# Grouped convolution of k and v with blocks of pixels as the held operand of the matmul

## The chip, the cores and the metric

The kernel runs on one core of one Trainium2 chip. The time is that of one execution in device microseconds; "the median" is over the timed runs. The engines are TensorE (PE, and PEld for its weight loads), VectorE (DVE), ScalarE (ACT), GpSimd (POOL) and SyncE (SP), which here issues all transfers. A matmul holds one operand of 128 x 128 in the array (the weight load) and moves the other one through it, column by column.

## What is computed

Two layers on x of 8 x 256 x 64 x 64, each with a group norm ahead and x added behind. The first is a linear attention over 64 heads of 8 channels, of which 32 come from a grouped convolution; the second is a 3 x 3 convolution in rounded numbers. The part that the change touches, cut from the reference:

```python
qkv = _conv2d(x, w_qkv)                               # 1 x 1, 768 channels
agg = _conv2d(qkv, w_dw, groups=3 * td, pad=2)        # 5 x 5, each channel by itself
agg = _conv2d(agg, w_pw, groups=3 * HEADS)            # 1 x 1 within groups of 8
ms = jnp.concatenate([qkv, agg], axis=1)
ms = ms.reshape(B, -1, 3 * DIM, H * W).transpose(0, 1, 3, 2)
q, k, v = jnp.split(ms, 3, axis=-1)
q, k = jax.nn.relu(q), jax.nn.relu(k)
v = jnp.pad(v, ((0, 0), (0, 0), (0, 0), (0, 1)), constant_values=1.0)
kv = jnp.einsum('bgnd,bgne->bgde', k, v)              # sum over all pixels n
out = jnp.einsum('bgnd,bgde->bgne', q, kv)
out = out[..., :-1] / (out[..., -1:] + EPS)
```

## The kernel before

Three stages follow one another, each a block of its own that all engines enter together. `phase_direct` makes q, k and v of the first 32 heads and stores qkv in HBM as grids; `phase_conv` makes k, v and q of the other 32 heads and sums k by v; `phase_out` finishes the attention and runs the second layer. Only `phase_conv` is changed.

An image is cut into 16 x 16 blocks of 4 x 4 pixels. A grid (17 x 17, with the border) holds for each of 128 rows (8 channels x 16 places in a block) the values of one kind of one head. The 5 x 5 kernel reaches over four blocks at most, so depthwise and pointwise convolution together are four matmuls of 128 x 128 at the shifts (dy, dx) of 0 and 1. All numbers are split into two f16 parts; `matmul_pairs` (lines 116 to 118) sums high by high, low by high and high by low.

`phase_conv` runs over 16 pairs of heads (`heads`, a loop of two heads on each engine) and within a head over four pairs of images `m`. Each engine's order is written out by hand; semaphores (`Signal`) join them. For one head TensorE does:

- `conv("k", m)` for the four pairs, `conv("v", m)` for the four pairs: 12 matmuls each, the convolution kernels `W5` held, 512 pixels of the grid `P` moved (rows of 16 out of 17);
- then for each pair: `transpose` of k and of v (8 each, line 1077, since the sum needs the pixels on the partitions), `conv("q", m)`, and `sum_kv(m)` (12 matmuls, lines 1093 to 1095) into a bank of its own.

ACT takes the high part of each convolution out of the bank (lines 977 and 986), DVE the low part (1009, 1013, 1016) into `KV16` or `Q16`. The transposes read `KV16`; ACT copies transposed k into `KT` (995), DVE transposed v into `VT` (1041). DVE also makes the sums per head from the result (1025 to 1030). SP loads kernels and grids one head ahead (931, 935) and stores q (943). POOL does nothing in this stage but to set `VT` to one at the start.

Of the kernel before, what the change touches and what calls it, by code (L numbers as in the profile page):

```python
# [22 lines left out]
C, S = 256, 64  # L23
NPIX = S * S
HEADS = 32
# [847 lines left out]
def phase_conv(nc, K):  # L873


    NB, bank, R = K.NB, K.bank, K.R
    PAIRS = NB // 2
    KIND = {"k": 0, "v": 1, "q": 2}
    with ExitStack() as st:
# [9 lines left out]

# [3 lines left out]
        KV16 = {k: sb(f"{k}16", [128, PAIRS, 2, 2 * NBLK], f16) for k in "kv"}  # L893
        KT = [sb(f"KT{i}", [128, 8, 128], f16) for i in range(2)]
        VT = [sb(f"VT{i}", [128, 8, 130], f16) for i in range(2)]
        MS = sb("MS", [128, 2, 128], f32)


        loads = NB + BLK
        p_in = [{k: signal(f"p_in_{k}{i}", loads, 16) for k in KIND} for i in range(2)]  # L900
        q_stored = [signal(f"q_stored{i}", NB, 16) for i in range(2)]
        zeroed = signal("zeroed", 2)
        c_full, c_high, c_done = (signal(n, 3 * PAIRS) for n in ("c_full", "c_high", "c_done"))
        tk_full, tv_full, kt_done, vt_done = (signal(n, PAIRS) for n in ("tk_full", "tv_full", "kt_done", "vt_done"))
        kv_full, ms_done, kv_read, r_done = (signal(n, PAIRS) for n in ("kv_full", "ms_done", "kv_read", "r_done"))
        ORDER = [("k", m) for m in range(PAIRS)] + [("v", m) for m in range(PAIRS)] + [("q", m) for m in range(PAIRS)]
        STEP = {key: i for i, key in enumerate(ORDER)}


        def bank_of(kind, m):  # L910
            return {"tk": 3 + m % 2, "tv": 5 + m % 2, "kv": 7}.get(kind, STEP.get((kind, m), 0) % 3)

        def ps(key):
            return bank[bank_of(*key)]

        def heads(e, body):
            with e.Fori(0, HEADS // 2) as hp:
                for odd in range(2):
                    body(e, hp, odd, 2 * hp + odd)

        with nc.Block() as block:
            @block.sync
            def _(sp):
                def load(odd, h, kind, former=True):
                    if former:

                        sp.wait_ge(c_full.sem, c_full.at(h - 2, STEP[kind, PAIRS - 1]))
                    group = KIND[kind] * HEADS + h
                    sig = p_in[odd][kind].sem
                    for a in range(BLK):  # L930
                        sp.dma_start(W5[odd][kind][a * 32:(a + 1) * 32, :],
                                     dview(K.kern5, group * (32 * 2 * EROW) + (BLK - 1 - a) * 4 * D,
                                           (2 * EROW, 32), (EHALF, 4), (1, TW // 2))).then_inc(sig, 16)
                    for b in range(NB):
                        sp.dma_start(P[odd][kind][:, b, :],
                                     dview(K.grids, group * (D * POS * 2 * GRID) + b * (6 * 128 * POS * 2 * GRID),
                                           (2 * GRID, POS), (POS * 2 * GRID, D), (1, 2 * GRID))).then_inc(sig, 16)

                def store(odd, h):
                    for b in range(NB):  # L940
                        if b % 2 == 0:
                            sp.wait_ge(c_done.sem, c_done.at(h, STEP["q", b // 2]))
# [4 lines left out]
                def body(sp, odd, h):  # L947
                    for kind in KIND:
                        load(1 - odd, h + 1, kind)
                    store(odd, h)  # L950

                for kind in KIND:
                    load(0, 0, kind, former=False)
# [3 lines left out]
                body(sp, 0, HEADS - 2)  # L957
                store(1, HEADS - 1)
# [9 lines left out]

            @block.scalar
            def _(act):  # L970
                def body(act, hp, odd, h):
                    def high(kind, m):
                        act.wait_ge(c_full.sem, c_full.at(h, STEP[kind, m]))
                        if kind == "q":
                            if m == 0:
                                act.wait_ge(q_stored[odd].sem, q_stored[odd].at(hp, -1))
                            act.activation(view(Q16[odd], 2 * m * 2 * NBLK, (2 * NBLK, 2), (1, NBLK)),  # L977
                                           view(ps((kind, m)), 0, (NBLK, 2), (1, NBLK)), ACT.Relu)\
                                .then_inc(c_high.sem, 1)
                        else:  # L980

                            if kind == "k":
                                act.wait_ge(tk_full.sem, tk_full.at(h, m - PAIRS))
                            else:
                                act.wait_ge(tv_full.sem, tv_full.at(h, m - PAIRS))
                            act.activation(KV16[kind][:, m, 0, :], ps((kind, m))[:],  # L986
                                           ACT.Relu if kind == "k" else ACT.Copy).then_inc(c_high.sem, 1)

                    for kind in "kv":
                        for m in range(PAIRS):  # L990
                            high(kind, m)
# [754 lines left out]
```

## Time and profile before

| | us |
|---|---|
| median of 3 timed runs | 3477.22 (3474.72 to 3482.58) |
| profiled execution, first to last instruction | 3504.9 |
| TensorE busy | 3247.5 (93%) |
| DVE busy | 1982.0 (57%) |
| ACT busy | 1250.3 (36%) |
| POOL busy | 704.9 (20%) |

The profile's page gives no other time for the profiled execution than its span. It is 0.8% above the median of the timed runs. Busy shares are averages over three stages with different limits. A matmul's record reaches from its start to a modelled end, and the next one starts before it, so sums of records say more than the time that passed.

### The profile page before, as it was taken

To read this page: it belongs to the slowest core of one execution; us is meant where nothing else is said; L and a number is where in the kernel's file an instruction comes from. 1 tells how busy PE (TensorE), PEld (TensorE's weight loads), DVE (VectorE), ACT (ScalarE), POOL (GpSimd) and SP (SyncE) were. 2 spreads that over 40 slices of the span, in tenths; PEclk is the share of its full clock that TensorE was granted. 3 is DMA by queue.
4 is the path that set the end of the run, shared out by engine and by line. 5 is a ranking of instruction groups with operands and counts; after the bars stand their busy time and mean duration, and the time that the engine had idled before them with its cause. 6 is when DMAs were issued, how large, how long until landed. Compare 5 with 4: busy or idle time off the path is not lost. (4 is left out here: it accounts for less than half of the span.)

```text
span 3504.9 us, 64640 instructions
## 1 busy us (share of the span) xinstructions
PE 3247.5 (93%) x22288; PEld 1820.3 (52%) x22288; DVE 1982.0 (57%) x3683; ACT 1250.3 (36%) x2065; POOL 704.9 (20%) x592
## 2 busy tenths in 40 slices
PE   3888999899989997999999999999997899999999
PEld 1556655556656663555555555555544454545554
DVE  6766766666667653333333333333337877777873
ACT  3636465554647452222222222222222222222210
POOL 5122221313041211000000000000005444434340
PEclk8999999999999998999999999999996999999999
DMA  6888887888877876555455554555433343333331
GB/s 181 165 203 132 215 149 172 169 169 170 163 172 136 186 133 170 147 139 140 131 134 139 139 138 131 139 139 141 129 95 133 97 138 128 126 123 110 120 132 67
DMA packets 505726, 502.92 MB, mean 143 GB/s; under 512 B 32048, under 2 KB 412080, under 8 KB 505520
## 3 DMA queue, kind: packets, MB, share of 16 engines
q1 hardware_dynamic: 505520, 500.14, 58.7%
q8 instruction: 134, 2.20, 0.3%
q14 instruction: 72, 0.59, 0.1%
HBM read 277.06 MB, written 222.95 MB: 143 GB/s over the span
## 5 line engine op out<-in xcount | busy, mean ns | idle before, releaser
L1648 PE MATMUL bank<-o_XQ,o_w 128*128 128x512 f16 x2304 | 521.9, 385 | 9.0 <-issue 5.0
L1648 PEld LDWEIGHTS bank<-o_XQ,o_w 128*128 128x128 f16 x2304 | 226.2, 99 | 282.3 <-issue 20.8
L529 DVE TENSOR_TENSOR d_G<-bank,d_G 128x512 f16<-128x512 f32 x384 | 262.3, 686 | 171.3 <-ACT d_G L386 166.1
L116 PE MATMUL bank<-d_XH,d_wqh 128*128 128x512 f16 x768 | 300.7, 392 | 42.1 <-DVE d_G L529 24.1
L386 ACT ACTIVATE d_G<-bank 128x512 f16<-128x512 f32 x384 | 233.0, 609 | 218.6 <-PE bank L118 218.3
L117 PE MATMUL bank<-d_XH,d_wql 128*128 128x512 f16 x768 | 300.5, 391 | 0.0
L118 PE MATMUL bank<-d_XL,d_wqh 128*128 128x512 f16 x768 | 299.8, 390 | 0.0
L1261 POOL MEMSET o_XQ<- 128x8712 f16 x2 | 17.1, 8562 | 1277.1 <-issue 1277.1
L1013 DVE SCALAR_TENSOR_TENSOR c_k<-bank,c_k 128x512 f16<-128x512 f32 x128 | 88.6, 692 | 271.3 <-ACT c_k L986 271.3
L1009 DVE SCALAR_TENSOR_TENSOR c_Q<-bank,c_Q 128x512 f16<-128x512 f32 x128 | 88.5, 692 | 263.8 <-ACT c_Q L977 263.8
L334 POOL TENSOR_TENSOR d_qhl<-d_qf,d_qhl 128x512 f16<-128x512 f32 x128 | 145.5, 1159 | 454.0 <-ACT d_qhl L418 454.0
L1016 DVE TENSOR_TENSOR c_v<-bank,c_v 128x512 f16<-128x512 f32 x128 | 88.5, 692 | 261.9 <-ACT c_v L986 261.9
L116 PE MATMUL bank<-c_Pk,c_W5k 128*128 128x512 f16 x512 | 201.3, 393 | 15.8 <-DMA c_Pk<-grids 15.8
L1278 POOL TENSOR_TENSOR o_qhl<-o_qf,o_qhl 128x512 f16<-128x512 f32 x128 | 146.5, 1165 | 288.3 <-ACT o_qhl L1343 288.3
L1336 ACT ACTIVATE o_rdx<-o_rden 128x1024 f32<-128x1024 f32 x64 | 67.6, 1057 | 374.5 <-DVE o_rden L1478 374.5
L117 PE MATMUL bank<-c_Pk,c_W5k 128*128 128x512 f16 x512 | 201.1, 393 | 0.0
L118 PE MATMUL bank<-c_Pk,c_W5k 128*128 128x512 f16 x512 | 201.0, 393 | 0.0
L116 PE MATMUL bank<-c_Pv,c_W5v 128*128 128x512 f16 x512 | 200.6, 392 | 0.0
L116 PE MATMUL bank<-c_Pq,c_W5q 128*128 128x512 f16 x512 | 200.5, 392 | 0.0
L118 PE MATMUL bank<-c_Pv,c_W5v 128*128 128x512 f16 x512 | 200.5, 392 | 0.0
L118 PE MATMUL bank<-c_Pq,c_W5q 128*128 128x512 f16 x512 | 200.5, 392 | 0.0
L117 PE MATMUL bank<-c_Pq,c_W5q 128*128 128x512 f16 x512 | 200.4, 392 | 0.0
(179 smaller groups left out, 7077.9 us busy)
## 6 DMA issues: line engine op xcount, KB each, us to landing
grids<-d_G SPq DMA_DIRECT2D x96, 1156.0 KB, 16.8
c_Pk<-grids SPq DMA_DIRECT2D x256, 144.5 KB, 2.8
c_Pv<-grids SPq DMA_DIRECT2D x256, 144.5 KB, 2.8
c_Pq<-grids SPq DMA_DIRECT2D x256, 144.5 KB, 2.8
d_X<-xp SPq DMA_DIRECT2D x32, 1024.0 KB, 14.6
d_XR<-xp SPq DMA_DIRECT2D x64, 512.0 KB, 4.5
x1a<-d_XR SPq DMA_DIRECT2D x64, 512.0 KB, 5.5
qconv<-c_Q SPq DMA_DIRECT2D x256, 128.0 KB, 2.3
```

What stands on the lines that cost most here:

```text
L116: nc.tensor.matmul(out, wh, mh, start=start, stop=False)
L117: nc.tensor.matmul(out, wl, mh, start=False, stop=False)
L118: return nc.tensor.matmul(out, wh, ml, start=False, stop=stop)
L334: pool.tensor_tensor(A["qhl"][n % 2][:, t, 1, :], A["qf"][n % 2][:, t, :], A["qhl"][n % 2][:, t, 0, :], ALU.subtract).then_inc(ql_done.sem, 1)
L386: act.activation(view(G[T % 3], grid_offset(n), (GRID, 2), (GW, 16), (1, 16)), view(ps(("p", T, n)), 0, (256, 2), (16, 16), (1, 16)), ACT. ...
L529: nc.vector.tensor_tensor(view(G[T % 3], off + PART, *dims), view(ps(("p", T, n)), 0, (256, 2), (16, 16), (1, 16)), view(G[T % 3], off, *d ...
L1009: ins = nc.vector.scalar_tensor_tensor(view(Q16[odd], (2 * m * 2 + 1) * NBLK, *dims), view(ps((kind, m)), 0, (NBLK, 2), (1, NBLK)), 0.0, v ...
L1013: ins = nc.vector.scalar_tensor_tensor(KV16["k"][:, m, 1, :], ps((kind, m))[:], 0.0, KV16["k"][:, m, 0, :], ALU.max, ALU.subtract)
L1016: ins = nc.vector.tensor_tensor(KV16["v"][:, m, 1, :], ps((kind, m))[:], KV16["v"][:, m, 0, :], ALU.subtract)
L1278: pool.tensor_tensor(A["qhl"][n % 2][:, t, 1, :], A["qf"][n % 2][:, t, :], A["qhl"][n % 2][:, t, 0, :], ALU.subtract).then_inc(ql_done.sem, 1)
L1336: act.activation(view(A["rdx"][n % 2], 0, (D, 128), (1, D)), view(A["rden"][n % 2], 0, (1, 128), (0, D)), ACT.Copy).then_inc(rx_done.sem, 1)
L1648: ins = nc.tensor.matmul(ps(("c", i))[:], w1[:, tap * 2 + kt, mt * 128:(mt + 1) * 128], view(XQ[par], kt * PADW * PADW + (8 * n + tap // 3 ...
```

## The change

The convolutions of k and v swap their operands: 128 pixels of the grid are held, and the 128 columns of the convolution kernel are moved through. The result has the pixels on the partitions, as the sum needs it, so the transposes and their two copies are dropped. As 128 pixels have to lie in a row to be held, two copies of each grid (for dx = 0 and 1) in rows of 16 blocks are made within the core, `X`: those of k by ACT, those of v by POOL, for the next head while this one is worked on. ACT and DVE write high and low parts directly into `KT` and `VT`. The order on TensorE is now by pairs (k, v, q, sum), banks come two to a kind, kernels and grids have signals of their own, the grids of k and v are loaded two heads ahead, and the last two heads stand behind the loop instead of in it.

```diff
+        SHIFTED = GW * BLOCKS
+        X = [{k: sb(f"X{k}{i}", [128, NB, 2, 2, SHIFTED], f16) for k in "kv"} for i in range(2)]
...
+        def heads(e, body):
+            with e.Fori(0, HEADS // 2 - 1) as hp:
+                for odd in range(2):
+                    body(e, hp, odd, 2 * hp + odd, True)
+            for odd in range(2):
+                body(e, HEADS // 2 - 1, odd, HEADS - 2 + odd, odd == 0)
+
+        def rows_of_blocks(kind, odd, m, dx):
+
+            raw = view(P[odd][kind], 2 * m * 2 * GRID + dx, (GRID, 4), (GW, GW), (1, BLOCKS))
+            return view(X[odd][kind], (2 * m * 4 + dx) * SHIFTED, (2 * SHIFTED, 4), (BLOCKS, GW), (1, BLOCKS)), raw
...
+                def body(sp, odd, h, following=True, further=True):
+                    if following:
+                        for kind in KIND:
+                            load_kernels(1 - odd, h + 1, kind)
+                        load_grids(1 - odd, h + 1, "q")
+                    if further:
+                        for kind in "kv":
+                            load_grids(odd, h + 2, kind)
+                    store(odd, h)
...
+                def lay_dense(odd, use, former, h):
+                    pool.wait_ge(p_in[odd]["v"].sem, p_in[odd]["v"].at(use, NB - 1))
+                    pool.wait_ge(full["v"].sem, full["v"].at(former, PAIRS - 1))
+                    pool.wait_ge(gated.sem, gated.at(h, -1))
+                    pool.tensor_tensor(gate[:, 1:2], gate[:, 0:1], gate[:, 0:1], ALU.add).then_inc(gated.sem, 1)
+                    for m in range(PAIRS):
+                        for dx in range(2):
+                            dst, raw = rows_of_blocks("v", odd, m, dx)
+                            pool.tensor_copy(dst, raw).then_inc(dense["v"].sem, 1)
...
+                    for m in range(PAIRS):
+                        split_k(m)
+                        split_v(m)
+                        split_q(m)
+                        if following:
+                            lay_dense(1 - odd, hp + odd, h - 1, m)
...
+                    def conv_blocks(kind, m):
 
                         if m == 0:
-                            pe.wait_ge(p_in[odd][kind].sem, p_in[odd][kind].at(hp, loads - 1))
...
+                            pe.wait_ge(w_in[odd][kind].sem, w_in[odd][kind].at(hp, BLK - 1))
+                        pe.wait_ge(dense[kind].sem, dense[kind].at(h, 2 * m + 1))
+                        pe.wait_ge(done[kind].sem, done[kind].at(h, m - 2))
+                        for u in range(4):
+                            img, s = u // 2, u % 2
+                            for i, (dy, dx) in enumerate(SHIFTS):
+                                x = [view(X[odd][kind], ((2 * (2 * m + img) + part) * 2 + dx) * SHIFTED
+                                          + (8 * s + dy) * BLOCKS, (1, 128)) for part in range(2)]
+                                ins = matmul_pairs(nc, ps(kind, m)[:, u * 128:(u + 1) * 128], x, kernels(kind, dy, dx),
+                                                   i == 0, i == 3)
+                        ins.then_inc(full[kind].sem, 1)
...
-                    for kind in "kv":
-                        for m in range(PAIRS):
-                            conv(kind, m)
                     for m in range(PAIRS):
-                        transpose("k", m)
-                        transpose("v", m)
-                        conv("q", m)
+                        conv_blocks("k", m)
+                        conv_blocks("v", m)
+                        conv_channels("q", m)
                         sum_kv(m)
```

On TensorE, before, behind the last convolution of v of a head, where the first pair's transposes stand (`c_k` and `c_v` are `KV16`, `id` the unit matrix):

```order
L118 MATMUL bank<-c_Pv,c_W5v 128x512
L1070 ISA
L1077 MATMUL bank<-id,c_k 128x128 x8
L1077 MATMUL bank<-id,c_v 128x128 x8
L1056 REGISTER_ALU
L116 MATMUL bank<-c_Pq,c_W5q 128x512
```

The same engine now, where one pair's sum ends and the next pair begins (`c_Xk` is the copy that is held):

```order
L1139 MATMUL bank<-c_VT,c_KT 128x129
L1103 REGISTER_ALU
L1104 REGISTER_ALU
L116 MATMUL bank<-c_W5k,c_Xk 128x128
L117 MATMUL bank<-c_W5k,c_Xk 128x128
L118 MATMUL bank<-c_W5k,c_Xk 128x128
```

The transposes are gone, and in place of 12 matmuls of 512 columns for k there follow 48 of 128 columns, as many for v. On ACT a pair of images before (high part of q behind the copy of transposed k):

```order
L995 ACTIVATE c_KT<-bank 128x1024
L973 REGISTER_ALU
L976 ISA
L977 ACTIVATE c_Q<-bank 128x2x256
L994 REGISTER_ALU
```

and a pair now, in the loop:

```order
L1022 ACTIVATE c_KT<-bank 128x512
L1026 ACTIVATE c_VT<-bank 128x4x128
L1033 ACTIVATE c_Q<-bank 128x2x256
L1016 ACTIVATE c_Xk<-c_Pk 128x4x272 x2
L1021 REGISTER_ALU
```

The two copies of 4 x 272 elements stand behind the three evictions of the pair. SP's first transfers of the stage, before:

```order
L931 DMA c_W5k<-kern 32x4x256 x4
L935 DMA c_Pk<-grids 128x1x578 x8
L931 DMA c_W5v<-kern 32x4x256 x4
L935 DMA c_Pv<-grids 128x1x578 x8
L931 DMA c_W5q<-kern 32x4x256 x4
L935 DMA c_Pq<-grids 128x1x578 x8
```

and now:

```order
L945 DMA c_Pk<-grids 128x1x578 x8
L933 DMA c_W5k<-kern 32x4x256 x4
L945 DMA c_Pv<-grids 128x1x578 x8
L933 DMA c_W5v<-kern 32x4x256 x4
L945 DMA c_Pq<-grids 128x1x578 x8
L933 DMA c_W5q<-kern 32x4x256 x4
L945 DMA c_Pk<-grids 128x1x578 x8
L945 DMA c_Pv<-grids 128x1x578 x8
```

The grids moved ahead of the kernels of their kind, and the grids of k and v of the second head follow at once.

## Rows read from the trace of the kernel before

**Rows 1.** Cores: span and mean granted clock of TensorE.

```profile
core 0: 3504.9 us, clock 0.965
```

**Rows 2.** Windows: length, busy us (records) of PE, PEld, DVE, ACT, POOL; clock, DMA, GB/s.

```profile
1600.00:2400.00 800.00, 800.00 (x5174) 409.34 (x5173) 298.31 (x565) 225.63 (x325) 0.00 (x0) 1.00 0.52 137
```

**Rows 3.** Waits, 1600 to 2400: who waited for whom, us, times, longest.

```profile
ACT c_k L986 <- PE bank L118: 194.6, 83, 2.9
```

**Rows 4.** TensorE in order of time, first k and first v: start, us.

```profile
2500.02 0.39 PE L116 MATMUL bank<-c_Pk,c_W5k 128*128 128x512 f16 x1
...
2511.05 0.39 PE L116 MATMUL bank<-c_Pv,c_W5v 128*128 128x512 f16 x1
```

**Rows 5.** TensorE in order of time, one pair's sum and the transposes.

```profile
2052.93 0.22 PE L1093 MATMUL bank<-c_VT,c_KT 128*128 128x129 f16 x1
...
2053.61 0.61 PE L1077 MATMUL bank<-id,c_k 128*128 128x128 f16 x8
...
2054.50 0.39 PE L116 MATMUL bank<-c_Pq,c_W5q 128*128 128x512 f16 x1
```

**Rows 6.** Stretches of the first stage with small matmuls, columns as above.

```profile
106.10:121.40 15.30, 13.64 (x227) 12.85 (x228) 11.54 (x26) 12.09 (x23) 0.00 (x0) 1.00 1.10 285
112.00:115.20 3.20, 3.19 (x56) 3.15 (x56) 2.23 (x4) 2.53 (x6) 0.00 (x0) 1.00 1.02 399
```

**Rows 7.** TensorE in order of time in that stretch.

```profile
112.02 0.22 PE L760 MATMUL bank<-d_TV,d_qhl 128*128 128x129 f16 x1 [0.71 <-DVE d_TV L540]
...
114.27 1.06 PE L744 MATMUL bank<-id,d_G 128*128 128x128 f16 x16
```

**Rows 8.** TensorE's weight loads in order of time.

```profile
2052.93 0.10 PEld L1094 LDWEIGHTS bank<-c_VT,c_KT 128*128 128x128 f16 x1
2052.98 0.10 PEld L1095 LDWEIGHTS bank<-c_VT,c_KT 128*128 128x128 f16 x1
```

**Rows 9.** Groups by line, 1600 to 2400: busy us, mean ns, idle before.

```profile
L995 ACT ACTIVATE c_KT<-bank 128x1024 f16<-128x1024 f16 x80 | 81.8, 1022 | 31.4 <-PE bank L1077 31.4
...
L1013 DVE SCALAR_TENSOR_TENSOR c_k<-bank,c_k 128x512 f16<-128x512 f32 x83 | 57.4, 692 | 165.0 <-ACT c_k L986 165.0
...
L1041 DVE COPY c_VT<-bank 128x1024 f16<-128x1024 f16 x80 | 54.4, 680 | 0.0
...
L986 ACT ACTIVATE c_k<-bank 128x512 f16<-128x512 f32 x83 | 49.6, 597 | 194.6 <-PE bank L118 194.6
```

**Rows 10.** Groups by line over the whole span.

```profile
L1270 POOL TENSOR_TENSOR o_QS<-o_QD 128x512 f32<-128x512 f16 x128 | 150.8, 1207 | 5.1 <-DMA o_QD<-qconv 5.1
...
L1336 ACT ACTIVATE o_rdx<-o_rden 128x1024 f32<-128x1024 f32 x64 | 67.6, 1057 | 374.5 <-DVE o_rden L1478 374.5
...
L320 POOL MEMSET d_TV<- 128x1040 f16 x2 | 1.9, 982 | 0.0
```

**Rows 11.** DMA queues, 1600 to 2400: packets, MB, share (all queues).

```profile
q1 hardware_dynamic: 128968, 109.64, 52.0%
```

**Rows 12.** DMA queues in the first stage, 400 to 1200.

```profile
q8 instruction: 54, 0.88, 0.5%
```

**Rows 13.** Waits of TensorE, 400 to 1200.

```profile
PE bank L744 <- issue: 8.4, 5, 2.2
```

**Rows 14.** TensorE in order of time at the last stage's jump back.

```profile
2930.19 0.83 PE L1648 MATMUL bank<-o_XQ,o_w 128*128 128x512 f16 x3 [0.20 <-issue]
2933.38 4.82 PE L1648 MATMUL bank<-o_XQ,o_w 128*128 128x512 f16 x15 [2.36 <-issue]
```

**Rows 15.** The stretch behind it: length, PE busy, granted clock, DMA share.

```profile
2933.40:2936.60 3.20, 3.20 (x9) 0.55 0.16 58
```

**Rows 16.** All engines in order of time at the stage's start.

```profile
1345.38 3.05 SPq L931 DMA_DIRECT2D c_W5k<-kern  x4
...
1348.48 5.08 SPq L935 DMA_DIRECT2D c_Pk<-grids  x8
...
1355.82 0.61 PE L116 MATMUL bank<-c_Pk,c_W5k 128*128 128x512 f16 x1 [15.84 <-DMA c_Pk<-grids]
```

More of the change, by code:

```diff
@@ L878, in phase_conv @@
     KIND = {"k": 0, "v": 1, "q": 2}
+    BLOCKS = S // BLK
+    SHIFTS = ((0, 0), (0, 1), (1, 0), (1, 1))
     with ExitStack() as st:
@@ L892, in phase_conv @@
         Q16 = [sb(f"Q16{i}", [128, NB, 2, NBLK], f16) for i in range(2)]
-        KV16 = {k: sb(f"{k}16", [128, PAIRS, 2, 2 * NBLK], f16) for k in "kv"}
-        KT = [sb(f"KT{i}", [128, 8, 128], f16) for i in range(2)]
-        VT = [sb(f"VT{i}", [128, 8, 130], f16) for i in range(2)]
+        KT = [sb(f"KT{i}", [128, 2, 4, 128], f16) for i in range(2)]
+        VT = [sb(f"VT{i}", [128, 2, 4, 130], f16) for i in range(2)]
+        gate = sb("gate", [128, 2], f32)
         MS = sb("MS", [128, 2, 128], f32)
-        loads = NB + BLK
@@ L910, in bank_of @@
[L910 to L914, printed above, removed]
+        zeroed = signal("zeroed", 3)
+        gated = signal("gated", 1)
+        dense = {k: signal(f"{k}_dense", 2 * PAIRS) for k in "kv"}
+        full = {k: signal(f"{k}_full", PAIRS) for k in KIND}
+        high = {k: signal(f"{k}_high", PAIRS) for k in KIND}
+        done = {k: signal(f"{k}_done", PAIRS) for k in KIND}
@@ L923, in _, with load_kernels, load_grids @@
             def _(sp):
[L924 to L929, printed above, removed]
+                def load_kernels(odd, h, kind, again=True):
+                    if again:
+                        sp.wait_ge(full[kind].sem, full[kind].at(h - 2, PAIRS - 1))
                     for a in range(BLK):
                         sp.dma_start(W5[odd][kind][a * 32:(a + 1) * 32, :],
-                                     dview(K.kern5, group * (32 * 2 * EROW) + (BLK - 1 - a) * 4 * D,
-                                           (2 * EROW, 32), (EHALF, 4), (1, TW // 2))).then_inc(sig, 16)
+                                     dview(K.kern5, (KIND[kind] * HEADS + h) * (32 * 2 * EROW) + (BLK - 1 - a) * 4 * D,
+                                           (2 * EROW, 32), (EHALF, 4), (1, TW // 2))).then_inc(w_in[odd][kind].sem, 16)
+                def load_grids(odd, h, kind, again=True):
+                    if not again:
+                        pass
+                    elif kind == "q":
+                        sp.wait_ge(full["q"].sem, full["q"].at(h - 2, PAIRS - 1))
+                    else:
+                        sp.wait_ge(dense[kind].sem, dense[kind].at(h - 2, 2 * PAIRS - 1))
                     for b in range(NB):
                         sp.dma_start(P[odd][kind][:, b, :],
-                                     dview(K.grids, group * (D * POS * 2 * GRID) + b * (6 * 128 * POS * 2 * GRID),
-                                           (2 * GRID, POS), (POS * 2 * GRID, D), (1, 2 * GRID))).then_inc(sig, 16)
+                                     dview(K.grids, (KIND[kind] * HEADS + h) * (D * POS * 2 * GRID)
+                                           + b * (6 * 128 * POS * 2 * GRID),
+                                           (2 * GRID, POS), (POS * 2 * GRID, D), (1, 2 * GRID)))                            .then_inc(p_in[odd][kind].sem, 16)
                 def store(odd, h):
```

185 lines of the change are left out of this document (87 added, 98 removed).

## The prediction, made before the changed kernel was run

> **What bounds the kernel now.** I read the span first, then a table of stages, then the waits, then the order of time on TensorE. The span is 3504.9 us [rows 1], 27.7 us (0.8%) above the 3477.2 us median of the timed runs. The change is confined to one stage, and TensorE's clock was granted in full there, so I take the us worked out from the profiled execution off the median unscaled. In 800 us in the middle of the convolution stage TensorE is busy for 800.00 us at a granted clock of 1.00, DVE for 298 us, ACT for 226 us, POOL not at all, and the DMA engines at 0.52 [rows 2]. ACT waits for TensorE's convolutions, DVE for ACT [rows 3, 9]; nobody keeps TensorE waiting. So in this stage a microsecond less of TensorE is a microsecond less of time, as long as the other engines keep up.
>
> A busy sum is of no use for the price of a matmul, as a record lasts 0.39 us while the next one starts 0.23 us later. The price is the distance of starts. 48 matmuls of 512 columns lie between the first k and the first v convolution of a head: (2511.05 - 2500.02) / 48 = 0.2298 us each [rows 4]. The 12 of a pair's sum of k and v take 2053.61 - 2052.93 = 0.68 us (0.0567 each), and the 16 transposes behind them (8 of k, 8 of v) 2054.50 - 2053.61 = 0.89 us (0.0556 each) [rows 5]. A head has four pairs of images, and a pair costs 36 x 0.2298 + 0.89 + 0.68 = 9.84 us, a head 39.4 us; 32 heads make 128 pairs.
>
> **TensorE, part by part.** Removed per pair: 16 transposes, 0.89 us, and 24 matmuls of 512 columns for k and v, 5.52 us. Added: 2 x 48 = 96 matmuls of 128 columns, each with a weight load of its own. The products are the same; only which operand is held has been swapped. Unchanged: 12 matmuls of q (2.76 us) and the 12 sums (0.68 us).
>
> So everything hangs on the price of a 128-column matmul with its own load, in runs of 96, and the trace has shorter runs of the kind. Two groups of sums with the 16 transposes of f16 blocks between them, in the first stage: from 112.02 to 114.27, that is 12 + 16 + 12 = 40 matmuls in 2.25 us, 0.0563 us each [rows 7]; over 56 in a row 3.19 us, 0.0570 each [rows 6]. The loads last 0.10 us but start 0.05 to 0.06 us apart [rows 8], so they overlap with each other and with the matmuls. I take 0.0563 (block held, 128 columns moved, result in f32: the nearest row), with the bounds 0.0556 (transposes) and 0.0570.
>
> 96 x 0.0563 = 5.40 us. A pair then costs 5.40 + 2.76 + 0.68 = 8.84 us instead of 9.84: 1.00 us less, **128 us** over 128 pairs (by the bounds 119 to 137).
>
> Here a page of the Trainium skill speaks against the change. TensorE: Matmul & The Clock Gate, section "Back-to-back issue gap", gives for a sustained stream of weight load and matmul about 81 ns at 128 columns. By that figure the 96 would be an estimated 7.8 us and the kernel some 200 us slower. This trace differs: 57 ns over 56 matmuls, and 227 of them in 15.3 us with the waits for DVE included [rows 6].
>
> **The other engines.** ACT loses the copy of transposed k (1022 ns a pair) and DVE that of v (680 ns) [rows 9]. ACT gains two copies per pair of 4 x 272 = 1088 f16 elements. No row shows one; the nearest is a copy of 1024 f32 within SBUF at 1057 ns, so about 1.1 us [rows 10]. ACT per pair: 3 x 0.60 + 2.2 = 4.0 us of 8.84. The copies stand behind the pair's three evictions, so what is queued behind them is the next pair's first eviction, whose matmuls end 2.7 us into that pair; a delay reaches TensorE only from about 3.5 us a copy. POOL gets eight copies per head, each between 1.0 us (a memset of 1040 f16: 982 ns) and 2.6 us (1207 ns for 512 elements, scaled to 1088) [rows 10]: at most 20.5 us of a head's 35.4, and a head ahead of their use. I take 1.8 us. DVE comes to about 3.0 us per pair. The eviction of v and its remainder (0.60 + 0.69 us and two handoffs) lie beside q's convolution of 2.76 us, ahead of the sums that wait for them. All of this costs nothing while the price holds.
>
> SP issues as many transfers per head as before, 44, at 5.08 / 8 = 0.635 us [rows 16]: 28 us of 35.4. The loads of k and v now run two heads ahead, and the DMA share rises by a tenth to about 0.58.
>
> **The start.** Now: first load issued at 1345.38, first matmul 1355.82 [rows 16]. Afterwards the grids of k come first; they land at about 1352.7, two ACT copies and the kernels of k (1355.3) let TensorE begin as before. Then the v grids (issued until 1358.4, landed 1360.6) need two POOL copies, until about 1364.4, while TensorE is through with its first 48 at about 1359.6. q waits for its kernels, which now come behind its grids, until about 1370.8. Pair 0 ends at about 1374.3 instead of 1364.6: with the slow clock of the start, which both kernels pay, some **9 us** (5 to 14).
>
> **Feeding the instructions.** The loop of two heads grows from 512 matmuls and loads each to 960 and 960. During the convolution stage the trace moves no instructions at all [rows 11], so the old loop stays within the core. The loops of the other stages are longer and are fetched again in each pass (54 packets in 800 us) [rows 12]. There TensorE stops once per pass in the middle of a group without a wait, 8.4 us in five passes, 1.7 us each [rows 13]; and at the jump back of the last stage it stops for 0.20 + 2.36 us [rows 14] and then runs at a granted clock of 0.55 for 3.2 us [rows 15], which costs some 1.6 us more. Whether the new loop still fits I can't read from any row. Bounds: nothing (as the old loop), and 4.1 us in each of 15 passes, 62 us. I take 0.6 x 1.7 = 1.0 us a pass, **15 us**, since a dense stream of small matmuls is what the rows of 1.7 us show.
>
> On this the Trainium skill has a rule (Runtime: NRT & Kernel Launch, "Instruction fetch mechanics"): TensorE holds 2048 instructions, in blocks of 256, and a taken branch to a block that is not held waits for its transfer. That the loops of the other stages are fetched and the present one isn't agrees with it [rows 11, 12]. By it the new loop of 1945 instructions would lie just under the limit, or just over it with what is fetched ahead.
>
> **Sum:** 128 - 9 - 15 = 104 us less. 3477 - 104 = **3373 us** (the profiled execution: about 3401).
>
> **Rivals.**
> A. The jump back stalls as in the last stage: the loop doesn't fit, TensorE stops 2.5 us at each pass, and the clock falls. 15 x 4.1 = 62 us instead of 15: 128 - 9 - 62 = 57, 3420 us. For it: the two loops that are longer do it [rows 12 to 15]. Against: ahead of the jump stand the q matmuls and sums, 3.4 us of work that may cover it, and the first stage shows only 1.7 us a pass.
> B. Slower than before: in runs of 96 the weight loads no longer hide. The longest run in the trace is 56, and what waited ahead of it may have carried it. If each load's 0.10 us (97 ns) [rows 8] were paid, a pair would take 96 x 0.097 + 12 x 0.097 + 2.76 = 13.2 us, 3.4 more than now: 3477 + 435 + 24 = 3936 us. The point from which it decides: 104 / (128 x 96) = 8.5 ns above 56.3, so at 65 ns a matmul the gain is gone. Against: 227 in 15.3 us are 60 ns of busy time each, on a stretch where DVE is the brake [rows 6]; at 60 ns the time would be 3418 us, still in the range. The page of the Trainium skill on TensorE named above ("Back-to-back issue gap") stands for this rival; its 81 ns would make an estimated 3714 us.
> C. POOL's copies become the bound: only from 35.4 / 8 = 4.4 us a copy, 1.7 times the dearest row. At 5.5 us a head takes 44 us, and the kernel 3373 + 32 x 8.6 = 3648 us.
>
> That the change doesn't do what it says is excluded: the built order has the transposes gone and the 96 in their place.
>
> **How the numbers follow.** Forecast 0.69 (3345 to 3400 by the bounds of its terms), A 0.19, B 0.07, C 0.03, no measurable difference by several small losses 0.02. Low end: 3477 - (137 - 5) = 3345. High end: the dear price, start and jump together, 119 - 14 - 62 = 43, that is 3434. Within these lie the forecast and nearly all of A. Faster by more than 0.2% (7 us, about what a measurement of this kernel can tell from no change) 0.89, within 0.03, slower 0.08.
>
> **What would show it.** Starts of the 128-column matmuls of c_Xk 56 ns apart over a whole run of 48, and 35.4 us from head to head; no wait of TensorE for c_Xv but at the start, there some 5 us; ACT copies near 1.1 us, POOL's between 1.0 and 2.6; in the queue for instructions either nothing (the jump is free) or some eight packets per pass, with a stop of TensorE near the first matmul of an even head. Wrong it would be by a distance of starts above 60 ns, by a granted clock below 1.00 in the middle of the stage, or by TensorE waiting for c_X in every pair.

## The result and the profile after

| | before | after |
|---|---|---|
| median of the timed runs, same chip | 3479.9 us (3474.72 to 3485.47) | 3396.39 us (3393.56 to 3408.56) |
| ratio, 95% interval | | 0.9766 (0.9745 to 0.9787) |
| profiled execution, span | 3504.9 us | 3396.9 us |
| convolution stage, first load issued to the last matmul of a sum | 1272.8 us | 1202.3 us |
| from there to the end | 886.7 us | 874.6 us |

The kernel became 83.5 us faster: inside the range, 23 us above the forecast of 3373. The spans of the two profiled executions differ by more, 108.0 us. Of this, 25.4 us lie ahead of the stage that was changed: it began at 1345.38 before and at 1319.96 after. In the executions profiled for this study, all with the same first stage, it began anywhere from 1317.6 to 1358.5, so that share is not the change's. What is left is 70.5 us in the convolution stage and 12.1 us behind it, together 82.6, which fits the medians.

Windows of the kernel after, columns as in [rows 2], which the first row answers to:

```profile
1600.00:2400.00 800.00, 773.02 (x10349) 633.61 (x10348) 267.15 (x518) 327.12 (x432) 184.63 (x196) 0.98 0.56 147
1400.00:1414.00 14.00, 11.79 (x143) 8.73 (x140) 5.49 (x11) 6.57 (x9) 0.00 (x0) 0.99 0.68 183
1414.10:1418.10 4.00, 4.00 (x46) 4.00 (x47) 0.00 (x0) 0.00 (x0) 0.00 (x0) 0.62 0.69 187
1418.10:1425.00 6.90, 6.90 (x90) 5.30 (x88) 1.82 (x3) 2.26 (x4) 4.43 (x6) 1.00 0.67 185
1787.20:1790.00 2.80, 2.80 (x51) 2.80 (x52) 0.00 (x0) 0.00 (x0) 2.80 (x3) 1.00 0.48 123
```

TensorE is no longer busy throughout: 773 of 800 us, at a mean granted clock of 0.98 instead of 1.00. The other rows show where this comes from. Just ahead of 1414.10 the engine idles, and the 4 us behind that run at 0.62; then it is 1.00 again. The last row is one of the few such places where the clock held.

TensorE in order of time, after: the second pair's begin, a jump back of the loop, and the next v:

```profile
1350.03 0.22 PE L116 MATMUL bank<-c_W5k,c_Xk 128*128 128x128 f16 x1
...
1358.83 0.22 PE L116 MATMUL bank<-c_W5k,c_Xk 128*128 128x128 f16 x1
...
1414.10 0.29 PE L116 MATMUL bank<-c_W5k,c_Xk 128*128 128x128 f16 x1 [2.31 <-ACT c_Xk L1016]
1414.18 0.31 PE L117 MATMUL bank<-c_W5k,c_Xk 128*128 128x128 f16 x1
1414.28 0.31 PE L118 MATMUL bank<-c_W5k,c_Xk 128*128 128x128 f16 x1
...
1417.16 0.23 PE L118 MATMUL bank<-c_W5k,c_Xk 128*128 128x128 f16 x1
1417.23 0.22 PE L116 MATMUL bank<-c_W5k,c_Xk 128*128 128x128 f16 x1
...
1418.23 0.22 PE L116 MATMUL bank<-c_W5v,c_Xv 128*128 128x128 f16 x1
...
1787.17 0.23 PE L116 MATMUL bank<-c_W5k,c_Xk 128*128 128x128 f16 x1 [2.11 <-ACT c_Xk L1016]
...
1789.86 0.22 PE L116 MATMUL bank<-c_W5v,c_Xv 128*128 128x128 f16 x1
```

A pair takes 1358.83 - 1350.03 = 8.80 us. The first matmul of a head that stands behind the jump back comes 2.31 us late; then matmuls start 0.107 us apart, half of full speed, until 1417.2, and 0.056 apart from there. So 48 of them take 4.13 us instead of 2.69, as at 1787.17. The loop has 14 jumps back, and there are 14 such stops, 2.0 to 3.0 us each, 34.8 us in all; behind 11 of them the slow start adds 1.3 to 1.6 us, 16.8 us in all. That is some 52 of the stage's 1202 us.

Waits of TensorE and ACT in the whole span, after (us, times, longest):

```profile
ACT c_KT L1022 <- PE bank L118: 156.1, 126, 5.4
PE bank L116 <- ACT c_Xk L1016: 31.8, 13, 2.8
PE bank L116 <- issue: 3.0, 1, 3.0
```

The profile puts 13 of the 14 stops down to ACT's copies, and one to "issue". The first label is doubtful: ACT is ahead of TensorE, whose convolutions it waits for in 126 cases, and the same copies are waited for at the odd heads, where no stop stands.

Groups by line, after, and the instruction queue from 1450 to 2400 (packets, MB, share):

```profile
L116 PE MATMUL bank<-c_W5v,c_Xv 128*128 128x128 f16 x2048 | 351.9, 220 | 2.9 <-DMA c_W5v<-kern 2.9
...
L1016 ACT ACTIVATE c_Xk<-c_Pk 128x1088 f16<-128x1088 f16 x256 | 268.6, 1101 | 20.8 <-DMA c_Pk<-grids 20.8
L999 POOL COPY c_Xv<-c_Pv 128x1088 f16<-128x1088 f16 x256 | 266.9, 1093 | 0.0
```

```profile
q8 instruction: 116, 1.90, 0.8%
```

The copies cost 1.10 us on ACT and 1.09 on POOL, and TensorE waits for v nowhere but at the start. The queue for instructions was empty in this stage before [rows 11]; now 116 packets of 16 KB pass in 950 us, 9.1 in each pass of 74.4 us.

### The profile page after: what moved, and what is told of

It reads as the page before. It is cut to its first block and busy times, and to the rows that moved or that the text cites. A ratio compares the mean times of both kernels' runs of the same rounds, so it can differ in the third digit from the quotient of the medians.

```text
span 3396.9 us, 78161 instructions
## 1 busy us (share of the span) xinstructions
PE 3122.1 (92%) x29456; PEld 2110.5 (62%) x29456; DVE 1904.5 (56%) x3555; ACT 1377.7 (41%) x2193; POOL 974.8 (29%) x881
## 5 line engine op out<-in xcount | busy, mean ns | idle before, releaser
L116 PE MATMUL bank<-c_W5k,c_Xk 128*128 128x128 f16 x2048 | 367.7, 225 | 50.9 <-ACT c_Xk L1016 31.8
L118 PE MATMUL bank<-c_W5k,c_Xk 128*128 128x128 f16 x2048 | 367.8, 225 | 0.0
L117 PE MATMUL bank<-c_W5k,c_Xk 128*128 128x128 f16 x2048 | 367.8, 225 | 0.0
L116 PE MATMUL bank<-c_W5v,c_Xv 128*128 128x128 f16 x2048 | 351.9, 220 | 2.9 <-DMA c_W5v<-kern 2.9
L117 PE MATMUL bank<-c_W5v,c_Xv 128*128 128x128 f16 x2048 | 351.8, 220 | 0.0
L118 PE MATMUL bank<-c_W5v,c_Xv 128*128 128x128 f16 x2048 | 351.6, 220 | 0.0
L1016 ACT ACTIVATE c_Xk<-c_Pk 128x1088 f16<-128x1088 f16 x256 | 268.6, 1101 | 20.8 <-DMA c_Pk<-grids 20.8
L999 POOL COPY c_Xv<-c_Pv 128x1088 f16<-128x1088 f16 x256 | 266.9, 1093 | 0.0
L1053 DVE SCALAR_TENSOR_TENSOR c_KT<-bank,c_KT 128x512 f16<-128x512 f32 x128 | 88.5, 692 | 273.9 <-ACT c_KT L1022 273.9
L116 PEld LDWEIGHTS bank<-c_W5k,c_Xk 128*128 128x128 f16 x2048 | 206.7, 101 | 53.8 <-issue 53.8
L1059 DVE TENSOR_TENSOR c_VT<-bank,c_VT 128x512 f16<-128x512 f32 x128 | 88.5, 692 | 258.1 <-ACT c_VT L1026 258.1
L341 POOL TENSOR_TENSOR d_XH<-d_X,d_zero 128x512 f16<-128x512 f32 x64 | 80.9, 1264 | 527.2 <-PE bank L118 522.0
```

The costliest lines, as they stand in the source:

```text
L116: nc.tensor.matmul(out, wh, mh, start=start, stop=False)
L117: nc.tensor.matmul(out, wl, mh, start=False, stop=False)
L118: return nc.tensor.matmul(out, wh, ml, start=False, stop=stop)
L999: pool.tensor_copy(dst, raw).then_inc(dense["v"].sem, 1)
L1016: act.activation(dst, raw, ACT.Copy).then_inc(dense["k"].sem, 1)
L1053: nc.vector.scalar_tensor_tensor(view(KT[m % 2], 512, (1, 512)), ps("k", m)[:], 0.0, view(KT[m % 2], 0, (1, 512)), ALU.max, ALU.subtract)\
```

## The experiments

Two theories for the lost 52 us. **Jump**: the loop of 1945 instructions isn't held, the jump back waits for its first packet, and the clock falls in the pause. **Copies**: ACT's copies of k come late at every second head, as the label says. Kernels that were measured together ran on one chip, and the chips differ (before: 3479.9, 3502.65, 3511.15, 3500.51 and 3487.82 us), so ratios and lengths of the stage are compared; times in the expectations are against 3479.9.

### The 32 heads written out on TensorE

```diff
-                heads(pe, body)
+                for hp in range(HEADS // 2):
+                    for odd in range(2):
+                        body(pe, hp, odd, 2 * hp + odd, True)
```

> The changed kernel, with TensorE's 32 heads of the convolution stage written out one after the other instead of a loop of two; the other engines keep their loops. Jump theory: the 14 stops of 2.0 to 3.0 us ahead of every even head (and the slow clock behind them, together some 3.9 us each, 54 us) come from the jump back, behind which instructions have to be fetched; without a jump they are gone: about 3342 us, pairs 8.80 us apart throughout, instructions fetched as before (about 8 packets per two heads). Copy theory (the profile's own label: TensorE waits for ACT's c_Xk): the copies come no earlier, so the stops stay and the time is 3396.

Measured: 3359.04 us (3351.60 to 3365.09), ratio to before 0.9598 (0.9576 to 0.9619). The stage takes 1147.9 us, 54.4 less than with the loop. Windows of this kernel, columns as above, and its instruction queue from 1450 to 2400:

```profile
1600.00:2400.00 800.00, 798.56 (x10879) 652.75 (x10876) 281.15 (x545) 344.09 (x454) 195.14 (x207) 1.00 0.59 154
```

```profile
q8 instruction: 103, 1.69, 0.7%
```

TensorE is busy again for 798.56 of 800 us at 1.00, with ACT's copies as they were: the copies are out, and the label was wrong. It is not the transfer of instructions that costs time either, since these 103 packets came with two stops in all, 1.09 and 0.34 us; it is the jump to one that hasn't come. The count also gives a packet's size: 948 us are 26.9 heads of 972 instructions, so 254 a packet. (The trace has a few more instructions than the counts used here, 977 in a head written out and 1974 in a pass of the loop, by which a packet is 255. The packets counted below come out the same either way.)

### A loop of four heads, after and before

```diff
-                heads(pe, body)
+                with pe.Fori(0, HEADS // 4 - 1) as it:
+                    for j in range(4):
+                        body(pe, 2 * it + j // 2, j % 2, 4 * it + j, True)
+                for h in range(HEADS - 4, HEADS):
+                    body(pe, h // 2, h % 2, h, True)
```

> The changed kernel, with TensorE's loop of the convolution stage four heads long instead of two (seven passes, four heads behind the loop). Jump theory: 6 jumps back instead of 14, 8 x 3.9 = 31 us less: about 3365 us, stops only ahead of every fourth head. Copy theory: a stop at each even head as before, 3396 us.

Measured: ratio 0.9677 (0.9653 to 0.97), stage 1170.0 us, six stops of 1.98 to 3.02 us at the six jumps. Six jumps cost 1170.0 - 1147.9 = 22.1 us, 3.7 each; 14 cost 54.4, 3.9 each.

The same on the kernel before, whose loop of 1062 instructions becomes one of 2124:

> The kernel before, with TensorE's loop four heads long instead of two, nothing else changed (eight passes, 7 jumps back). Jump theory: the loop of 1024 matmuls and loads is now too long to be held, instructions are fetched in each pass and each jump stops TensorE as in the changed kernel: 7 x 3.9 = 27 us more than before, about 3507. If the stops belong to the copies or the new order of loads: no fetch-bound stop, 3480, no difference.

Measured: ratio 1.0037 (1.0021 to 1.0054), the stage 1292.7 us, 19.9 longer. That is 2.8 us for each of the seven jumps, where 3.9 were expected. TensorE in order of time in this kernel, two of the seven jumps, and its instruction queue from 1450 to 2400:

```profile
1841.13 0.40 PE L116 MATMUL bank<-c_Pk,c_W5k 128*128 128x512 f16 x1 [2.30 <-issue]
...
2001.14 0.40 PE L116 MATMUL bank<-c_Pk,c_W5k 128*128 128x512 f16 x1 [2.23 <-issue]
```

```profile
q8 instruction: 59, 0.97, 0.4%
```

A kernel without any dense copies gets such stops too, now labelled "issue", as soon as its loop is long enough: 2.0 to 2.3 us at each of the seven jumps. The granted clock fell behind only two of them (0.57 over 4 us), which is why a jump cost less here. The kernel as a whole lost less than the stage did, as the last stage became 15 us shorter (see below).

### The convolutions of q behind everything else in a head

```diff
                         conv_blocks("k", m)
                         conv_blocks("v", m)
+                        if m >= 1:
+                            sum_kv(m - 1)
+                    conv_channels("q", 0)
+                    sum_kv(PAIRS - 1)
+                    for m in range(1, PAIRS):
                         conv_channels("q", m)
-                        sum_kv(m)
```

ACT's and DVE's orders were changed to match.

> The changed kernel, with q's convolutions of pairs 1 to 3 moved to the end of a head on all engines (the sums a pair later), so that the 36 q matmuls of 512 columns (8.3 us) stand right ahead of the jump instead of 12 of them and 12 sums (3.4 us). Jump theory: TensorE's queue holds work for longer than the fetch takes, so most or all of the 54 us is hidden: 3342 to 3360 us. Copy theory: the copies of c_Xk come no earlier, stops as before, 3396 or more.

Measured: ratio 0.9624 (0.96 to 0.9649), stage 1152.3 us, counted here to the last matmul of q, which now ends it. TensorE in order of time, the two longest of 11 stops, and the queue:

```profile
1789.86 0.23 PE L116 MATMUL bank<-c_W5k,c_Xk 128*128 128x128 f16 x1 [0.99 <-issue]
...
2074.42 0.23 PE L116 MATMUL bank<-c_W5k,c_Xk 128*128 128x128 f16 x1 [0.90 <-issue]
```

```profile
q8 instruction: 120, 1.97, 0.8%
```

The loop is fetched as before, but at 11 of the 14 jumps TensorE stops for 0.15 to 0.99 us and at the others for less, and the granted clock stays at 1.00 behind all of them. Ahead of it now stand 36 matmuls of 512 columns, 8.3 us of work; in the changed kernel it was 3.4 us (12 of them and a sum), and that didn't cover it.

### Where a loop is still held

```diff
-                                ins = matmul_pairs(nc, ps(kind, m)[:, u * 128:(u + 1) * 128], x, kernels(kind, dy, dx),
-                                                   i == 0, i == 3)
+                                w = kernels(kind, dy, dx)
+                                out = ps(kind, m)[:, u * 128:(u + 1) * 128]
+                                if kind in 'v':
+                                    nc.tensor.matmul(out, x[0], w[0], start=i == 0, stop=False)
+                                    ins = nc.tensor.matmul(out, x[0], w[1], start=False, stop=i == 3)
+                                else:
+                                    ins = matmul_pairs(nc, out, x, w, i == 0, i == 3)
```

> Of the three products of each convolution of v, the one of the low part of the pixels with the high part of the kernels is left out, so TensorE's loop of two heads falls from 1945 instructions to 1689 and 16 matmuls of v per pair go: 128 x 16 x 0.0558 = 114 us of the stage. Theory, instructions: if 1689 are held, no packets of instructions in the stage and no stops at even heads, stage 1202 - 114 - 54 = 1034 us; if they are not, packets and 14 stops of 2 to 3 us as in the changed kernel, stage 1088 us. Rival, ACT's copies of k: they come as before, one pair's shorter work makes the waits at even heads longer, no matter what the instruction queue shows: 1088 us or more.

The second kernel has `'kv'` in place of `'v'`.

> The product of the low part of the pixels with the high part of the kernels is left out for k and for v: loop of 1433 instructions, 229 us of work less. Theory, instructions: held (the loop of 1062 of the kernel before is), so no packets and no stops in the stage: 1202 - 229 - 54 = 920 us. SP's 44 issues of 0.635 us are then as long as a head (28 us), so it may come to 930 to 960 with waits for grids in place of stops. If not even this is held, 974 us with 14 stops at even heads. Rival, ACT's copies of k: stops at even heads stay or grow, 974 us or more.

Measured, one execution each: stage 1086.7 us for the loop of 1689, 1082.8 us for that of 1433. The first is nearly the length that was expected with stops, but for another reason. The instruction queue of the loop of 1689, from 1450 to 2400; a wait of TensorE in it; and SP in order of time:

```profile
q8 instruction: 4, 0.07, 0.0%
```

```profile
1638.88 0.40 PE L116 MATMUL bank<-c_Pq,c_W5q 128*128 128x512 f16 x1 [1.21 <-DMA c_Pq<-grids]
```

```profile
1703.72 5.59 SPq L945 DMA_DIRECT2D c_Pk<-grids  x8
1709.51 5.59 SPq L945 DMA_DIRECT2D c_Pv<-grids  x8
1715.36 6.00 SPq L954 DMA_DIRECT2D qconv<-c_Q  x8
1722.09 2.94 SPq L933 DMA_DIRECT2D c_W5k<-kern  x4
1725.25 2.81 SPq L933 DMA_DIRECT2D c_W5v<-kern  x4
1728.28 2.81 SPq L933 DMA_DIRECT2D c_W5q<-kern  x4
1731.28 5.82 SPq L945 DMA_DIRECT2D c_Pq<-grids  x8
1737.37 5.59 SPq L945 DMA_DIRECT2D c_Pk<-grids  x8
```

No packets to speak of (4 here, 3 with the loop of 1433), and no stop at an even head: 1689 instructions are held. Instead TensorE waits in 25 of the 32 heads at the first matmul of q, for the grids of q, which SP issues last of what a head needs. Some of these waits are labelled "issue", but they end as the grids land: those issued until 1737.1 are followed by TensorE's q at 1739.46. SP goes through its 44 transfers in 1737.37 - 1703.72 = 33.65 us, and that is now the head's length, whatever TensorE saves (31.6 us of work there, 28.1 with both kinds cut); SP's heads are as long in the second kernel as in the first. The expectation had 28 us for SP, from 0.635 us each at the stage's start; back to back they take 0.70 to 0.75, and between the groups lie 0.2 to 0.7 us. The next limit of this stage stands 1.5 us a head below TensorE's 35.2.

### The loop's place in the program

The prediction had drawn on a limit of 2048 instructions, from the Trainium skill (Runtime: NRT & Kernel Launch, "Instruction fetch mechanics"). The 1945 of this loop lie under it, and yet it is fetched. So the unchanged loop was moved along in the program by small matmuls ahead of it, in the 16 us in which TensorE waits for the first loads:

```diff
+                for _ in range(32):
+                    nc.tensor.matmul(ps("kv", 0)[:, 0:128], K.id16[:], K.id16[:], start=True, stop=True)
                 heads(pe, body)
```

> 32 small matmuls (64 instructions with their loads) of the unit matrix into a bank that is cleared afterwards stand ahead of TensorE's loop, in the 16 us in which it waits for the first loads; the loop keeps its 1945 instructions and begins 64 further on in the program. Rows so far: a loop of 1689 is held, the one of 1945 isn't. Theory, place: whether 1945 fit depends on where in the program the loop begins, so of the shifts by 64, 128 and 192 at least one runs without packets of instructions and stops, with a stage of 1202 - 54 = 1148 us, and at least one as the changed kernel, 1202 us with some 120 packets. Rival, length alone: 1945 don't fit wherever they lie, all three 1202 us. By the Trainium skill, Runtime: NRT & Kernel Launch, section Instruction fetch mechanics, which has blocks of 256 and 2048 in all, the loop lies on nine blocks in the changed kernel, and an estimate by counting is nine here too, so that this one would still be fetched.

The others have 64 and 96 in place of 32.

> The same with 64 small matmuls, a shift by 128 instructions. Theory, place: as for the shift by 64, one of the three at least has no packets and a stage of 1148 us, ratio to before 0.960. Rival, length alone: 1202 us, ratio 0.976. By the Trainium skill, Runtime: NRT & Kernel Launch, section Instruction fetch mechanics, this is the one of the three whose loop would lie on eight blocks, by an estimate that counts from the program's first instruction.

> The same with 96 small matmuls, a shift by 192 instructions. Theory, place: one of the three is held and one is fetched; which of them a row doesn't say. Rival, length alone: 1202 us with some 120 packets as in the changed kernel, ratio 0.976. By the Trainium skill, Runtime: NRT & Kernel Launch, section Instruction fetch mechanics, an estimate by counting puts this loop on nine blocks, so it would be fetched.

Measured: 0.9779 (0.9754 to 0.9805), stage 1196.6 us; 0.9772 (0.9751 to 0.9793), 1205.4 us; 0.9931 (0.9909 to 0.9954), 1255.9 us. All three are fetched, so the theory as it was put failed: no place found room for 1945. But length alone fails too, as the third is 54 us longer than the changed kernel. Instruction queue of the shift by 64, 1450 to 2400; then TensorE in order of time at a jump with the shift by 128, and with that by 192:

```profile
q8 instruction: 129, 2.11, 0.9%
```

```profile
2028.37 0.23 PE L116 MATMUL bank<-c_W5k,c_Xk 128*128 128x128 f16 x1 [2.20 <-ACT c_Xk L1016]
...
2031.98 0.23 PE L118 MATMUL bank<-c_W5k,c_Xk 128*128 128x128 f16 x1 [1.32 <-issue]
```

```profile
1437.10 0.23 PE L116 MATMUL bank<-c_W5k,c_Xk 128*128 128x128 f16 x1 [2.65 <-ACT c_Xk L1016]
...
1437.39 0.22 PE L118 MATMUL bank<-c_W5k,c_Xk 128*128 128x128 f16 x1
1440.46 0.29 PE L116 MATMUL bank<-c_W5k,c_Xk 128*128 128x128 f16 x1 [2.85 <-issue]
```

A second stop follows the first, 38 matmuls on at 4 of the 14 jumps with the shift by 128 (0.8 to 1.3 us), six matmuls on at all 14 with that by 192 (2.2 to 3.1 us); with the shift by 64 none follows. The distance shrinks by 32 matmuls and their loads, just the shift. So the program is cut into packets at fixed places, and where the loop's head lies close ahead of such a border the next packet is waited for as well. The shifted loops fetch 10 packets a pass (129, 127 and 122 in 950 us, at 74.2, 74.6 and 78.0 us a pass), the changed kernel 9. Counted back from the border (12 instructions of matmuls, a few others, and the shift of 192), the changed kernel's loop begins some 50 instructions into its packet of 254 and touches 8 packets, the shifted ones 9: each time one more is fetched than the loop touches. The loop of 1689, from the same place, touches 7. That gave the last test, 1689 moved by 128 with 64 small matmuls, so that it touches 8.

> The loop of 1689 instructions (v without the product of the low part of the pixels with the high part of the kernels, left out as before), with 64 small matmuls ahead of it, which shift it by 128. Rows so far: with the heads written out 103 packets pass in 948 us, that is 26.9 heads of 972 instructions, so a packet is some 254 instructions; the loop of 1945 fetches 9 packets a pass in the changed kernel and 10 in each of the shifted ones, and the extra stop stands 38 matmuls behind the loop's head with the shift by 128 and 6 with that by 192, so the borders of the pieces lie at fixed places in the program. Counted from there, the loop of 1689 lay on 7 pieces and was held, and the loop of 1945 on 8 and was not. Here 1689 lie on 8. Theory, number of pieces: fetched whole in each pass, 8 to 9 packets a pass of 67 to 71 us (110 to 130 in 950 us), stops of 2 to 3 us at even heads in all passes but the first. Rival, length alone: 1689 are held wherever they lie, at most 5 packets in 950 us, no stop at an even head.

Measured, one execution: stage 1149.7 us, 63.0 more than unshifted; waits for the grids of q, up to 4.3 us, remain beside the jumps. Its queue from 1450 to 2400, and TensorE at one of its jumps:

```profile
q8 instruction: 119, 1.95, 0.8%
```

```profile
1760.10 0.23 PE L116 MATMUL bank<-c_W5k,c_Xk 128*128 128x128 f16 x1 [1.97 <-ACT c_Xk L1016]
...
1763.87 0.23 PE L118 MATMUL bank<-c_W5k,c_Xk 128*128 128x128 f16 x1 [1.48 <-issue]
```

A loop of the same length is held at one place and fetched whole, 119 packets at 71 us a pass, or 9 a pass, when it lies 128 instructions further on. That is shown. That it lies on 7 packets there and on 8 here is reckoned from the borders; that the missing one is what the engine fetches ahead beyond the loop fits the extra packet a pass, but is argued only.

### The last stage

```diff
-                heads(pe, body)
+                with pe.Fori(0, HEADS // 2 - 1) as hp:
+                    for odd in range(2):
+                        body(pe, hp, odd, 2 * hp + odd)
+                for odd in range(2):
+                    body(pe, HEADS // 2 - 1, odd, HEADS - 2 + odd)
```

(in the kernel before)

> The kernel before with only TensorE's last two heads behind the loop, as the changed kernel has them. The loop keeps its length and stays held; what follows in the program moves by some 1060 instructions. Theory, place in the program: the convolution stage stays at 1273 us without packets, the last stage loses its two stops at the jump back (5.0 us and the slow clock behind them) and takes 875 to 878 us instead of 886.7: ratio 0.997. Rival, something else of the change (POOL's or SP's state, the order of memory) shortened the last stage: then it stays at 887 us and the ratio is 1.000.

Measured: ratio 0.9979 (0.9961 to 0.9997); stage 1273.0 us, last stage 874.3 us. Groups by line, the last stage's convolution, first of before, then of this kernel:

```profile
L1648 PE MATMUL bank<-o_XQ,o_w 128*128 128x512 f16 x2304 | 521.9, 385 | 9.0 <-issue 5.0 <-POOL o_XQ L1298 4.0
```

```profile
L1652 PE MATMUL bank<-o_XQ,o_w 128*128 128x512 f16 x2304 | 517.5, 383 | 4.3 <-POOL o_XQ L1302 4.1 <-issue 0.2
```

This kernel differs from the one before in TensorE's program alone, so it is the move of the code that shortens the last stage: its two stops at the jump back [rows 14] are gone, here as in the changed kernel. By the profiles it is 12.4 us shorter; by the timed runs the whole kernel is 7 us faster, with an interval of 1 to 14. The other kernels agree: with TensorE's code ahead of the last stage changed in twelve ways more, that stage took 872 to 878 us (in the kernel with q last, counted from its last matmul of q), and in none do the two stops stand. Two stops of 2.4 us with the slow stretch behind them [rows 15] account for some 8 of the 12; the rest, and why the place in the kernel before shows the stops and all others hide them, stays open.

### Kernels ahead of the grids at the start

The heads written out, and SP's first loads in the order kernels, grids for each kind:

```diff
-                for kind in KIND:
-                    load_grids(0, 0, kind, again=False)
-                    load_kernels(0, 0, kind, again=False)
+                load_kernels(0, 0, "k", again=False)
+                load_grids(0, 0, "k", again=False)
+                load_kernels(0, 0, "v", again=False)
+                load_grids(0, 0, "v", again=False)
+                load_kernels(0, 0, "q", again=False)
+                load_grids(0, 0, "q", again=False)
```

> TensorE's 32 heads written out, and at the start of the stage the kernels of each kind loaded ahead of its grids. Theory: the first three waits of TensorE are for the kernels and get shorter by what the grids ahead of them took in the queue, 4 to 8 us together, the rest of the stage stays at that of the heads written out (1147.9): 1140 to 1144 us, ratio to before 0.957 to 0.959. Rival: the copies on ACT and POOL, which then begin later, take the place of the kernels and the stage stays within 2 us of 1147.9.

Measured: ratio 0.9601 (0.9572 to 0.963), stage 1151.7 us: no gain. TensorE's first wait in this kernel, in order of time:

```profile
1360.30 0.27 PE L116 MATMUL bank<-c_W5k,c_Xk 128*128 128x128 f16 x1 [17.28 <-ACT c_Xk L1019]
```

The copies take the place of the kernels, as the rival said: the first matmul now comes 12.5 us behind the first load and not 9.4. But the stage became 3.8 us longer, where the rival had allowed 2: the two waits that follow shorten by only 1.4 us together, and later waits of 0.2 to 0.8 us for q add some 2.

## Why the prediction came out as it did

- **The price of the small matmul** held. 48 in 2.69 us are 0.056 each (predicted 0.0563), a pair 8.80 us (8.84): 128 x (9.84 - 8.80) = 133 us gained, where 128 were predicted. Rival B is out: matmuls start 56 ns apart over runs of 96 wherever the clock is 1.00. The Trainium skill gives 81 ns for it (TensorE: Matmul & The Clock Gate, "Back-to-back issue gap"); the trace differs.
- **The other engines** stayed hidden: ACT's copy 1.10 us (predicted 1.1), POOL's 1.09 (predicted 1.8, from the 1.0 to 2.6 that rows allowed; a plain f16 copy was nearer to the memset). Rival C needed 4.4 us a copy and had no ground. What was hidden closely is SP: predicted 28 us a head, it needs 33.65 when nothing holds it back.
- **The start** held, in its size and in its waits. Beyond its 128 pairs the stage took 1272.8 - 128 x 9.84 = 13 us before, and without the loop's stops 1147.9 - 128 x 8.80 = 21.5: 8 us (predicted 9). The first v and the first q of the kernel after, in order of time, and POOL's first two copies:

```profile
1337.83 0.22 PE L116 MATMUL bank<-c_W5v,c_Xv 128*128 128x128 f16 x1 [2.90 <-DMA c_W5v<-kern]
...
1345.02 0.39 PE L116 MATMUL bank<-c_Pq,c_W5q 128*128 128x512 f16 x1 [2.72 <-DMA c_W5q<-kern]
```

```profile
1335.60 2.12 POOL L999 COPY c_Xv<-c_Pv 128x1088 f16<-128x1088 f16 x2
```

  The profile puts v's wait down to its kernels, but these had all landed by 1337.08. What came last is POOL's second copy, which ended at 1337.7, 0.10 us ahead of the matmul; it is 0.10 or 0.11 us in the ten other kernels that have these copies. So v waited for POOL, as predicted, for 2.9 us and not some 5, and q for its kernels, which landed at 1344.78.
- **Feeding the instructions** is the term that was mis-sized: 15 us predicted, 54.4 measured, by taking the loop away. The loop is fetched, as was thought possible, but what counts isn't the price of a packet in a dense stream (1.0 us a pass): it is the jump back, 2.0 to 3.0 us and the slow clock behind it, 3.9 us for each of 14 jumps (the prediction counted 15): rival A's mechanism, held at 0.19, with its 4.1 us nearly right. A granted clock below 1.00 in the middle of the stage was a sign of being wrong that the prediction had named, and it came (0.98). The row for the jump stood there [rows 14, 15]; it was set aside for the 1.7 us of the first stage and for a cover of 3.4 us that was too short. By the rule that the prediction named from the Trainium skill (Runtime: NRT & Kernel Launch, "Instruction fetch mechanics") 1945 instructions would have been just under the limit, and by its blocks, as the expectations counted them, the shift by 128 would have been held. The runs agree with pieces of about 256, and differ in how many are held: by the count above the loop on 7 was, those on 8 were not, and the shift by 128 was fetched.
- **The last stage** gave back 12 us that no step had, as code that isn't touched was taken for free of effects.

With the measured terms: 133 - 8 - 54 = 71 us in the stage (70.5 measured), and 12 behind it, 82.6 of the 83.5. That the time came so near the forecast is in part luck: the feeding of instructions alone cost 39 us more than predicted, and the 12 us of the last stage, which no step had, hid a third of it. Without them the time would have been some 3408 us, outside the forecast's own 3345 to 3400 and nearer to rival A's 3420.

The best version is the changed kernel with TensorE's heads written out, 0.9598 of before; with q's convolutions last, the loop comes close to it (0.9624; the two intervals overlap).

## What to carry to other kernels

When a change lengthens a loop, count TensorE's instructions, loads included, in whole packets, of some 254 here: a loop that touched 8 of them by that count was fetched anew in each pass, and in the changed kernel each jump back then cost 3.9 us. Write the loop out, or put several us of long matmuls ahead of the jump. Doubt a label that names a producer which elsewhere is ahead: look whether the stop comes once a pass, and compare the ends of everything the instruction waits for, as at v's first matmul.

## What the hardware showed that was not expected

- Weights of their own for each 128 columns cost TensorE nothing measurable: 0.056 us per load and matmul in runs of 96 at a granted clock of 1.00, as dense per column as the 512-column matmuls on rows of 16 (0.2298 / 4 = 0.0575), or denser.
- In the changed kernel a pause of 2 to 3 us mostly halved the clock behind it for about 3 us (0.62 mean over 4 us), but not always: behind three of 14 stops, one of them of 2.11 us, it stayed at 1.00, and so it did behind five of the seven in the kernel before with a loop of four heads.
- Moving untouched code along in the program shortened it by 12 us in 887 by the profiles; the timed runs show 7 us (1 to 14).
